# Moving half of a layer's running sums out of an attention loop and into the feed-forward behind it

## The diff under test

Three things. The sums of batches 0 and 1 stay in the attention of layer 1: eight units over sixteen chunks, a unit per two chunks (chunks q = 0, 2 begin one, q = 1, 3 end it; the join and the store come in the chunk after). Those of batches 2 and 3 are made in the feed-forward, and never go through DRAM: GpSimd, idle there before, joins into `nl`. And `take_q` and `take_k` read PSUM once, as f32, and make the 16-bit half from the copy in SBUF. In the feed-forward x and the numerators have semaphores of their own, the sigmoid is split from the inversion, and the loops of SP, ACT and DVE over the batches are written out.

```diff
@@ layer1_attn
+        UNITS = 2 * CC
+        def unit(b, q):
+            return b * 2 + q // 2, (b // 2, b % 2 * 2 + q // 2)
...
@@ gpsimd
                     for q in range(CC):
                         it = b * CC + q
-                        wkv.join(pool, it, 0, it)
+                        if q % 2 == 0 and (q or not first):
+                            before = unit_before(b, q)[0]
+                            wkv.join(pool, before, 0, before)
                         qk_low(it + 1, 0)
+                        if q % 2 == 0:
+                            wkv.pool_ekv(pool, 0, unit(b, q)[0])
                         qk_low(it + 1, 1)
                         y_low(chunk_after(0, q, AHEAD)[1], it + AHEAD)
                         v_low(it + 1, q + 1)
-                        wkv.pool_prepare(pool, 0, it + 1)
+                        if q % 2 == 0:
+                            wkv.pool_eukv(pool, 0, unit(b, q)[0])
@@ scalar (take_k likewise)
                     act.wait_ge(s["qproj"], n + 1)
-                    act.activation(qk16[:, 0, 0], psp[:], ACT.Identity, bias=bq[:, q:q + 1], scale=SCALE / WSCALE)
                     act.activation(qkf[:, 0], psp[:], ACT.Identity, bias=bq[:, q:q + 1],
                                    scale=SCALE / WSCALE).then_inc(s["q"], 1)
+                    act.wait_ge(s["q"], n + 1)
+                    act.activation(qk16[:, 0, 0], qkf[:, 0], ACT.Copy).then_inc(s["q_hi"], 1)
@@ vector
                             if i == 0:
-                                wkv.dve_sums(dve, it, b, q * LAYERS + LAYER)
                                 log_sum(it + AHEAD, (q + AHEAD) % 2)
                             if i == 1:
                                 condition(it + AHEAD, (q + AHEAD) % 2, *chunk_after(b, q, AHEAD))
+                            u, (ub, uc) = unit(b, q)
+                            if i == 1 and q % 2 == 0:
+                                wkv.dve_ek(dve, u)
                             if i == 2:
                                 take_v(it + 1, (q + 1) % CC)
+                            if i == 2 and q % 2 == 0:
+                                wkv.dve_forward_ek(dve, u, ub, column(uc))
+                            if i == 3 and q % 2 == 0:
+                                wkv.dve_forward_ekv(dve, u, ub, column(uc))
+                                wkv.dve_euk(dve, u, ub, column(uc))
+                            if i >= 2 and q % 2:
+                                wkv.dve_backward(dve, u, ub, column(uc), i - 2)
...
                             if i == 3:
-                                bn, cn = chunk_after(b, q, 1)
-                                wkv.dve_prepare(dve, it + 1, bn, cn * LAYERS + LAYER)
@@ layer1_ffn
+        FIRST = 2
+        UNITS = (B - FIRST) * CC
+        wkv = Wkv(k, ctx, "wkvf", UNITS, 0, raws=UNITS, apart=nl)
@@ sync
+                load_x(1)
+                load_nl(1)
+                for u in range(UNITS):
+                    sp.dma_start(wkv.kt[u][:], wkv.source(FIRST + u // CC, u % CC)).then_inc(wkv.loaded[u], 16)
@@ gpsimd
+                for u in range(UNITS):
+                    wkv.pool_prepare(pool, u, u)
+                    if u % CC == 0:
+                        pool.wait_ge(s["y"], (FIRST + u // CC) * CC)
+                    wkv.join(pool, u, 0, 0)
@@ scalar
+                def outputs_and_next(b):
+                    act.preload_act_table_set("natural_log_exp_and_others")
+                    sigmoid(b + 1)
+                    if b == 0:
+                        for u in range(UNITS):
+                            wkv.act_prepare(act, u, u, 1)
+                    output(b, 0)
+                    if b + 1 >= FIRST:
+                        logs(b + 1)
+                    invert(b + 1)
+                    output(b, 1)
+                    act.preload_act_table_set("gelu_and_others")
+                    for co in range(2, CC):
+                        output(b, co)
@@ vector
+                def sums(b):
+                    for c in range(CC):
+                        u = (b - FIRST) * CC + c
+                        wkv.dve_prepare(dve, u, *unit(u))
+                        wkv.dve_sums(dve, u, *unit(u))
...
+                for b in range(B):
+                    if b + 1 < B:
+                        if b + 1 >= FIRST:
+                            sums(b + 1)
+                        condition(b + 1)
                     outputs(b)
```

More of the change, by code:

```diff
@@ L121, with __init__ @@
 class Wkv:
-    def __init__(self, k, ctx, name, tiles, slots, raws=1):
+    def __init__(self, k, ctx, name, tiles, slots, raws=1, apart=None):
         nc = k.nc
-        self.k, self.tiles, self.raws = k, tiles, raws
+        self.k, self.tiles, self.raws, self.apart = k, tiles, raws, apart
         def sb(n, s):
@@ L149, in raw @@
     def raw(self, u):
-        return self.ek_raw[u % 2 if self.raws == 2 else 0]
+        return self.ek_raw[u % self.raws if self.raws > 1 else 0]
     def source(self, b, c):
@@ L194, in join_den @@
         eng.wait_ge(s["back"], u * 2 + 1)
-        eng.tensor_tensor(self.bwd[:, 0, :], self.bwd[:, 0, :], self.euk[:], ALU.add).then_inc(s["den"], 1)
+        den = self.bwd[:, 0, :] if self.apart is None else self.apart[:, u % CC, 1, :]
+        eng.tensor_tensor(den, self.bwd[:, 0, :], self.euk[:], ALU.add).then_inc(s["den"], 1)
     def join_num(self, eng, u, slot, stores):
@@ L202, in join_num @@
             eng.wait_ge(self.stored[slot], stores * 16)
-        eng.tensor_tensor(self.nl[slot][:, 0, :], self.bwd[:, 1, :], self.eukv[:], ALU.add).then_inc(s["num"], 1)
+        num = self.nl[slot][:, 0, :] if self.apart is None else self.apart[:, u % CC, 0, :]
+        eng.tensor_tensor(num, self.bwd[:, 1, :], self.eukv[:], ALU.add).then_inc(s["num"], 1)
     def join(self, eng, u, slot, stores):
@@ L252, in dve_backward @@
             if not (isinstance(u, int) and u == 0):
-                dve.wait_ge(s["ln"], u)
+                dve.wait_ge(s["ln" if self.apart is None else "den"], u)
                 dve.wait_ge(s["num"], u)
@@ L1644, in layer1_attn, with unit_before, unit_after, column @@
         AHEAD = CC + 1
+        UNITS = 2 * CC
+        def unit(b, q):
+            return b * 2 + q // 2, (b // 2, b % 2 * 2 + q // 2)
+        def unit_before(b, q):
+            return (b * 2 - 1, ((b - 1) // 2, (b - 1) % 2 * 2 + 1)) if q == 0 else unit(b, 0)
+        def unit_after(b, q):
+            return unit(b, 2) if q < 2 else (b * 2 + 2, ((b + 1) // 2, (b + 1) % 2 * 2))
+        def column(c):
+            return c * LAYERS + LAYER
         def cols(t, j, lo=0, hi=None):
@@ L1737, in qk_low @@
                 def qk_low(n, kind):
-                    pool.wait_ge(s["k" if kind else "q"], n + 1)
+                    pool.wait_ge(s["k_hi" if kind else "q_hi"], n + 1)
                     pool.tensor_tensor(qk16[:, kind, 1], qkf[:, kind], qk16[:, kind, 0],
                                        ALU.subtract).then_inc(s["qk_low"], 1)
-                wkv.pool_prepare(pool, 0, 0)
                 for n in range(CC):
@@ L1764, in _ @@
                     batch(b, False)
+                wkv.join(pool, UNITS - 1, 0, UNITS - 1)
             @block.scalar
@@ L1852, in batch @@
                                 y_invert(it + AHEAD, (q + AHEAD) % 2)
-                                wkv.act_log(act, it, 0, b, q * LAYERS + LAYER, it)
-                                wkv.act_load(act, 0, *chunk_after(b, q, 1), it + 1)
+                                if q % 2 == 0 and (q or not first):
+                                    before, (ub, uc) = unit_before(b, q)
+                                    wkv.act_log(act, before, 0, ub, column(uc), before)
+                                if q % 2:
+                                    wkv.act_load(act, 0, *unit_after(b, q)[1], unit_after(b, q)[0])
                             if i == 2:
@@ L1859, in batch @@
                                 v_high(it + 1, q + 1)
-                            if i == 3:
-                                wkv.act_prepare(act, 0, it + 1, it + 2)
-                                wkv.act_store(act, it, 0, LAYER, b, q)
+                                if q % 2 == 0 and (q or not first):
+                                    before, (ub, uc) = unit_before(b, q)
+                                    wkv.act_store(act, before, 0, LAYER, ub, uc)
+                            if i == 3 and q % 2:
+                                after = unit_after(b, q)[0]
+                                wkv.act_prepare(act, 0, after, after + 1)
                 batch(0, True)
@@ L1868, in _ @@
                 act.activation(ot16[:, 0, CC - 1, :], psp[:], ACT.Copy).then_inc(s["ot_hi"], 1)
-                act.wait_ge(wkv.stored[0], 16 * B * CC)
-                act.wait_ge(wkv.loaded[0], 16 * (B * CC + 1))
+                wkv.act_log(act, UNITS - 1, 0, 1, column(CC - 1), UNITS - 1)
+                wkv.act_store(act, UNITS - 1, 0, LAYER, 1, CC - 1)
+                act.wait_ge(wkv.stored[0], 16 * UNITS)
```

(107 more changed lines are left out.)

5 lines of the change are left out of this document (3 added, 2 removed).

## The computation

```python
# _bi_wkv(r, k, v, w, u, time_emb); here k = v = fside, r = x
ek = jnp.exp(jnp.minimum(kf, 30.0)); ekv = ek * vf
def step(carry, x):
    a, b = carry
    ekv_t, ek_t = x
    a = a * decay + ekv_t
    b = b * decay + ek_t
    return ((a, b), (a, b))
_, (nf, df) = lax.scan(step, init, (ekv_t, ek_t))
_, (nb, db) = lax.scan(step, init, (ekv_t, ek_t), reverse=True)
euk = jnp.exp(jnp.minimum(u + kf, 30.0))
num = nf + nb - ekv + euk * vf
den = df + db - ek + euk
base = jax.nn.sigmoid(r) * (num / jnp.maximum(den, 1e-08))
out = base * (0.8 + 0.2 * tf)
...
x = x + _L1_attn_ref(_L1_cond_ref(x, fside, fside, ...), ...)    # sums "layer 2", 16 heads of 32
x = x + _L1_ffn_ref(_L1_cond2_ref(x, fside, fside, ...), ...)    # sums "layer 3", 512 -> 2048 -> 512
```

## The kernel as it stood

| | value |
|---|---|
| median of 3 runs | 2638.8 us (2637.32 to 2645.15) |
| the profiled execution's own time | 2640.12 us |
| its span | 2638.4 us |
| PE, DVE, ACT, POOL busy | 81%, 67%, 51%, 41% |
| attention of layer 1, 1900 to 2000 us | PE 81.97, DVE 73.70, ACT 57.05, POOL 30.87 us busy; PE clock 0.86 |
| attention of layer 1, 2000 to 2100 us | PE 79.77, DVE 76.07, ACT 62.48, POOL 33.77 us busy; PE clock 0.85 |
| feed-forward, 2500 to 2550 us | PE 50.00, DVE 7.91, ACT 18.47, POOL 0.00 us busy; PE clock 1.00 |

### Its profile

One profiled execution on the slowest core, in us unless ns is written; L12 is line 12 of the kernel. 1 busy time (PEld: TensorE's weight loads), 2 busy tenths in 40 slices (PEclk: granted clock), 3 DMA queues, 4 the chain that ended last, 5 costly groups with the idle time before them and its releaser, 6 DMA issues. The chain is left out here.

```text
span 2638.4 us, 43862 instructions
## 1 busy us (share of the span) xinstructions
PE 2124.7 (81%) x14585; PEld 1320.6 (50%) x14585; DVE 1771.3 (67%) x3464; ACT 1349.1 (51%) x3201; POOL 1092.5 (41%) x748
## 2 busy tenths in 40 slices
PE   0688887999999999999954499727887887875899
PEld 0355554656555566666634355414555555542344
DVE  7788877888878887867643299545767677753110
ACT  4566655555555555555534133235656565635432
POOL 5656565555545565544420255443323233320000
PEclk9989998999999999999985599957888888887999
DMA  4233223211222122211125744462333232326110
GB/s 157 76 96 97 85 87 98 97 65 58 70 89 84 65 74 66 93 61 62 63 86 219 283 136 136 165 246 77 120 105 120 90 136 81 105 92 223 72 72 24
DMA packets 114027, 279.00 MB, mean 106 GB/s; under 512 B 10576, under 2 KB 40656, under 8 KB 111184
## 3 DMA queue, kind: packets, MB, share of 16 engines
q1 hardware_dynamic: 94032, 221.69, 24.8%
q10 hardware_dynamic: 17280, 46.93, 5.0%
q0 software_dynamic: 2560, 8.39, 0.8%
HBM read 188.89 MB, written 80.74 MB: 102 GB/s over the span
## 5 line engine op out<-in xcount | busy, mean ns | idle before, releaser
L828 PE MATMUL ps_q<-a_y,a_w 128*128 128x512 f16 x1536 | 355.4, 381 | 0.0
L614 POOL TENSOR_TENSOR a_rb<-a_rb,a_rot 128x512 f32<-128x512 f32 x129 | 185.9, 1441 | 308.1 <-ACT a_rb L727 308.1
L828 PEld LDWEIGHTS ps_q<-a_y,a_w 128*128 128x128 f16 x1536 | 149.3, 101 | 162.7 <-issue 4.0
L182 POOL TENSOR_TENSOR wkv_ekv<-wkv_ek,wkv_kt 128x512 f32<-128x512 f32 x66 | 100.9, 1529 | 308.6 <-DVE wkv_ek L215 308.6
L255 DVE TENSOR_TENSOR_SCAN wkv_bwd<-wk_decay,wkv_tail,wkv_fwd 128x512 f32<-128x512 f32 x130 | 215.1, 1684 | 0.7
L618 POOL TENSOR_TENSOR a_qk<-a_ra,a_rb 128x512 f32<-128x512 f32 x129 | 204.6, 1586 | 18.9 <-POOL a_rb L614 0.5
L878 PE MATMUL ps_g<-a_o,a_wo 128*128 (+1 forms) x768 | 176.3, 379 | 13.2 <-POOL a_o L605 10.6
L845 PE MATMUL ps_s<-a_qk 128*128 128x512 f32 (+3 forms) x512 | 174.1, 462 | 14.3 <-POOL a_qk L618 14.3
L837 PEld LDWEIGHTS ps_v<-a_w,a_y 128*128 128x128 f16 x3072 | 176.9, 98 | 15.1
L867 PE MATMUL ps_o<-a_tt_,a_v 128*128 128x512 f32 (+3 forms) x512 | 174.2, 487 | 11.0 <-ACT a_tt_ L745 9.4
L837 PE MATMUL ps_v<-a_w,a_y 128*128 128x128 f16 x3072 | 182.0, 219 | 0.0
(11 more groups left out here) (249 smaller groups left out, 4876.3 us busy)
## 6 DMA issues: line engine op xcount, KB each, us to landing
a_w<-wqkv_split SPq DMA_DIRECT2D x48, 768.0 KB, 4.3
scratch_numlog<-wkv_nl ACTq DMA_DIRECT2D x48, 512.0 KB, 2.8
wkv_kt<-in_fT ACTq DMA_DIRECT2D x67, 256.0 KB, 2.7
a_wraw<-in_wqkv SPq DMA_DIRECT2D x18, 768.0 KB, 5.5
wqkv_split<-a_w SPq DMA_DIRECT2D x17, 768.0 KB, 7.1
a_stacks<-qk_parts SPq DMA_DIRECT2D x102, 128.0 KB, 2.6
gate_up<-in_gate_up SPq DMA_DIRECT2D x8, 1408.0 KB, 23.5
a_nlc<-scratch_numlog SPq DMA_DIRECT2D x18, 512.0 KB, 4.1
```

The lines of the kernel that those rows point to most:

```text
L614: pool.tensor_tensor(rb[:, n, :], rb[:, n, :], rot[:, 2 * n + 1, :], ALU.mult).then_inc(s["roped"], 1)
L828: mm = pe.matmul(psq[n][:], w16[:, i % 2, wp, n, c, :], y16[:, yp, c, :], start=c + m == 0, stop=c == CC - 1 and m == 2)
```

## A guess before measuring

The prediction took TensorE's idling on VectorE's queue to bound the attention. From 2638.8 us it took 50 for the attention and 4 for the feed-forward overlap, added 2 for loads and exponentials: about 2587, stated as 2590 us, range 2565 to 2620.

## On the chip

The kernel now needs 3.5% less time.

| | before | after |
|---|---|---|
| median | 2641.98 us of 4 runs (2637.32 to 2646.47) | 2551.61 us of 4 runs (2543.02 to 2553.72) |
| ratio, 95% interval | | 0.965 (0.9635 to 0.9665) |
| span of the profiled run | 2638.4 us | 2548.2 us |

The layers before this stage did not move: the first V copy of the attention (`take_v`) starts at 1799.5 us before and at 1800.5 us after. So the span can be cut at marks that both kernels have: first to last V copy (16 chunks of attention), then to the first matmul of the hidden layer, then to the end.

A forecast was written before the change was run, and what follows sets the result against it.

The forecast's parts named there:

- the right bound: Attention of layer 1: TensorE idles on VectorE, which serves heads one by one with the layer-3 sums in its queue.
- the right sign: Whole kernel: faster, with a chance of 0.91, against 0.04 within 0.3% and 0.05 slower.
- 50 us on the attention: Attention of layer 1: some 3.1 us saved per chunk, 50 us over 16 chunks.
- The K projection's wait for the subtraction behind the scans: Attention, K projection: its wait, 17.3 us in seven chunks, shrinks by about 2.0 us per chunk.
- The other waits of TensorE: Attention: TensorE's waits other than the K projection's shrink by 0.7 us per chunk.
- Faster matmuls: Attention: 0.4 us back per chunk; twelve projection matmuls had taken 4.39 us after a wait, 2.75 us a head earlier.
- The passage and the feed-forward: Feed-forward: first sigmoid overlaps about 4 us of the 10.23 us numerator transfer; loads and raw exponentials may cost 2 us.
- The output layer of batch 0: Feed-forward: loads and eight raw exponentials ahead of the first output may cost 2 us.
- The eight units in the feed-forward: Feed-forward: 9 us per unit, 36 us for four, fitting in a batch's 55.3 us of TensorE with about 10 us to spare.
- The reordered Q and K copies: Attention: they free the PSUM bank one 0.68 us copy earlier, counted within the 3.1 us per chunk.
- rounding 2587 up: Final sum: the terms gave about 2587 us, stated as 2590.

## Afterwards

### Why the prediction was wrong

**The main cause.** VectorE's queue set the pace of the attention loop of layer 1. The change shortened it by 66.8 us (403.8 to 337.0 us busy) and spread what was left, so TensorE was idle less (94.7 to 42.9 us) and ran its same matmuls faster (446.1 to 415.0 us). The attention fell by 82.9 of the 90.2 us between the two traces. With the changed kernel plus a load of scans and scalar operations on VectorE alone, 61.0 us of its time, the kernel took 2602.6 us instead of 2551.6. So time on VectorE, with no work added elsewhere, costs 51 us here (GpSimd's instructions grew by 4.2 us through contention). Moving units out and spreading them were also run apart. Spreading alone, with all sixteen units kept in the loop, gave 26 us (2616.7), with 14.6 us less VectorE time, as fewer of its instructions ran beside GpSimd's. The kernel with the eight units moved out, the new copies and the new feed-forward, but its remaining eight in one block, took 2591.9, 51 us less than before. Both together gave 90. That a shorter queue has gaps in which spread work fits would explain why this is more than the sum of the two, but no run shows it by itself. How much the feed-forward's new order gives alone was not run either; the traces have 8.3 us outside the attention.

**Where the forecast lost 38 us** (2590 against a median of 2551.6; 42 against the trace's 2548.2, by which the list goes). It named the right bound, VectorE, and the right sign, and put 50 us on the attention, which gave 82.9. It took a chunk to be 35.7 us (250 us for seven); a chunk was 33.8 us, and the window held more than seven, which moves no term by much. Against the traces:

- The K projection's wait for the subtraction behind the scans: forecast 2.0 us a chunk, measured 35.4 us over 16 chunks before and none after, 2.2 a chunk. Right.
- The other waits of TensorE: forecast 0.7 us a chunk, measured 59.3 to 42.9 us, 1.0 a chunk. Right in size, 5 us short.
- **Faster matmuls: forecast 0.4 us a chunk, measured 1.9. This is the step that failed.** TensorE's busy time fell from 446.1 to 415.0 us for the same 4423 matmuls. In the chunk that the forecast had read, TensorE stood 2.82 us before the first head, waiting for VectorE's half of the split. Within 0.9 us of its next matmul the granted clock was 0.50, 1.2 GHz, and it stayed there for some 10 us; in them twelve matmuls of the K projection took 4.39 us, where the Q projection's twelve had taken 2.75 at 1.00, 2.4 GHz. The forecast had these two numbers, a loss of 1.64 us in one projection, tied it to that projection's own wait of 1.46 us, and entered 0.4 for all matmuls of a chunk. The clock had fallen almost 7 us before that projection, behind an idle time at another place, and everything in between was slow too. The 32 projections alone fell from 110.5 to 89.3 us, 1.3 a chunk, and the turning from 101.2 to 96.7. The Trainium skill, "TensorE: Matmul & The Clock Gate", section "What's actually happening", states that the clock passes either half or all pulses, by how busy the engine has been; the trace agrees, with 0.50 and 1.00 and the fall behind an idle time. Taking the mean clocks, 0.86 over 540.8 us and 0.91 over 457.9, as mixtures of these two, my estimate is 151 us at half the clock before and 82 after. How much each of the shorter waits adds to that is open: with all sixteen units kept and spread, TensorE's idle time fell to 77.3 us, and its mean clock stayed at 0.86.
- VectorE's own time: the forecast priced the attention by TensorE's waits and did not ask what VectorE's whole queue would lose. Beside the sums, other instructions of VectorE got faster. The logarithm's sum went from 1689 to 693 ns and the bias from 1490 to 982, 23 us of VectorE over 16 chunks, since the first no longer runs beside GpSimd's joins, and the second less often beside its products.
- The passage and the feed-forward: forecast 2 us net, measured 8.3. The first batch's sigmoid now starts before the 10.3 us transfer of its numerators ends, so 3.2 us of ScalarE and VectorE work are left behind the transfer instead of 6.4, and the transfer starts 2.9 us sooner after the last V copy (35.5 instead of 38.4 us). The output layer of batch 0 was not later, as feared, but 1.6 us earlier, counted from the first hidden matmul (51.1 us before and 49.4 after to the last two of its four parts).
- The eight units in the feed-forward: forecast 36 us for four, 10 us to spare; measured 37.9 for the first four, with 8.7 and 8.5 to spare. Right.
- The reordered Q and K copies, which the forecast counted within the other terms: about 5 us in the changed kernel (2556.6 with the old order), barely clear of noise, and nothing in the kernel before (2643.6 with the new).

The attention came out 33 us under the forecast, the feed-forward 6, and 3 were lost in rounding 2587 up.

**What limits it now.** With no units left in the attention the kernel took 2549.7 us, the same as with eight. VectorE did 50 us less and stood 54 us more, half of it for scores of TensorE. TensorE was busy 424 of 462 us at a mean clock of 0.89, against 415 of 458 at 0.91. So the last eight units cost nothing in time. Whether TensorE's own work or its handshakes with ScalarE hold those 460 us wasn't tried.

### What to carry to other kernels

In a loop where engines pass work round, read off the busy time of the engine that the others wait for, and ask what its queue costs, not only what one wait costs: moving all of the work to other places in a full queue gave 26 us, moving half of it out and spreading the rest gave 90. Price an idle time of TensorE together with all that runs behind it at half the clock, and look for the idle time behind which the clock fell, not for the nearest one. Here TensorE stood 2.82 us, then ran some 10 us at half the clock, and one projection of twelve matmuls in that stretch took 1.64 us more. And before moving the next piece of work out, check that the queue is still the pace: the last 50 us of VectorE work here were worth nothing.

### What the runs showed of the hardware

VectorE and GpSimd hold each other up, by the kind of operation and by which of the two began first. Timeline of both in the feed-forward after:

```profile
2387.16 1.43 DVE L217 TENSOR_SCALAR wkvf_ek<-wkvf_ek_raw 128x512 f32<-128x512 f32 x1
2389.74 1.47 DVE L223 TENSOR_SCALAR wkvf_euk<-wkvf_ek_raw,wk_eu,wk_cap 128x512 f32<-128x512 f32 x1 [1.16 <-POOL f_nl L205]
2391.14 1.21 DVE L238 TENSOR_TENSOR_SCAN wkvf_fwd<-wk_decay,wkvf_ek 128x512 f32<-128x512 f32 x1
2392.27 2.21 DVE L244 TENSOR_TENSOR_SCAN wkvf_fwd<-wk_decay,wkvf_ekv 128x512 f32<-128x512 f32 x1
```

```profile
2386.22 2.09 POOL L196 TENSOR_TENSOR f_nl<-wkvf_bwd,wkvf_euk 128x512 f32<-128x512 f32 x1 [2.82 <-DVE wkvf_bwd L257]
2388.26 1.44 POOL L205 TENSOR_TENSOR f_nl<-wkvf_bwd,wkvf_eukv 128x512 f32<-128x512 f32 x1
...
2391.30 2.11 POOL L186 TENSOR_TENSOR wkvf_eukv<-wkvf_euk,wkvf_kt 128x512 f32<-128x512 f32 x1 [0.36 <-DVE wkvf_euk L223]
```

The scalar operation takes 0.42 us when GpSimd is idle, and 1.43 here, where it ends 0.3 us after the join that was running. The bias addition takes 479 ns where the attention has no units of sums, and 1490 beside two products in the kernel before. The maxima, which read PSUM, are 479 ns in both kernels. With the scans, whose two inputs lie in SBUF, the order shows. The scan at 2391.14 us began before GpSimd's product and took 1.21 us; the product beside it took 2.11, where one that meets no scan takes 1.27. The next scan began at 2392.27, under that product, and took 2.21 us, ending 1.1 us after it. GpSimd loses as well: its V subtractions went from 1152 ns to a mean of 1799, where the change puts a scan beside them (one at 2051.00 us took 1.84 us, with a scan on VectorE up to 2051.90); with the same eight units in a block at another head they were back at 1152. The Trainium skill, "SBUF — State Buffer", section "Who interferes with whom", states that VectorE shares a port pair with GpSimd, that a `tensor_scalar` can take it whole, that an instruction with two SBUF inputs meets GpSimd's reads there, and that whoever comes second is blocked; these durations agree with it.
